# Key-value sums of an attention kernel: the values as stationary side on four column strips, with transposes after them

## The chip, the cores and the metric

The kernel runs on one core of one Trainium2 chip. The metric is the device time of one execution in microseconds (us); lower is better. TensorE (PE, and PEld for its weight loads), VectorE (DVE), ScalarE (ACT), GpSimd (POOL) and SyncE (SP) each run their own program in order and meet through semaphores.

## The reference

A linear-attention layer over 4 sequences of 1024 tokens (width 128, 16 heads of 8, 32 random features for each head), then a mixture of 8 experts with the best 2 for each token. The part that the change touches is the sum over tokens:

```python
q_phi = sorf_phi(q, ...)                        # exp(phi - |q|^2 / 2) / sqrt(32)
k_phi = sorf_phi(k, ...)
S = jnp.einsum('chlm,chld->chmd', k_phi, v)     # per sequence c and head h: 32 x 8
sum_k = jnp.sum(k_phi, axis=2)                  # per sequence and head: 32
numer = jnp.einsum('chlm,chmd->chld', q_phi, S)
denom = jnp.maximum(jnp.einsum('chlm,chm->chl', q_phi, sum_k), EPS)
out = (numer / denom[..., None]) @ w_out.T      # after joining the heads
```

## The kernel before

The attention part works sequence by sequence (index `c`, four of them), each of `NT` = 8 tiles of 128 tokens. Every engine has a function `step(c, prev, cur, nxt)` that is written out by hand: in step `c` it does the sums and outputs of sequence `c` (`cur`), the projections, rotations and key transposes of sequence `c + 1` (`nxt`), and the output projection, layer norms and logits of sequence `c - 1` (`prev`). Step 0 has no `prev`, steps 1 and 2 are one hardware loop with all three, step 3 has no `nxt`. After the steps come the routing (from about 168 us) and 71 expert blocks (from about 235 us), which share nothing with the change but the arrays' space.

The 16 heads form `NG` = 4 groups of 4 heads. For a tile `t`, TensorE computes the key features (`phi_k`, line 710, float16), ScalarE takes their exponential into `kphi` (`features_k`, L502), and `sums(c, t)` (L724) adds `kphi` of the tile, transposed, times `vext` to `S_BANK`. `vext` holds, for each head, 8 values scaled by a factor of the token and the factor itself as a ninth column, so 36 columns a group. `factors` on ScalarE (L530 to L533) writes the factors, `scale_v` on GpSimd (L376) the scaled values. `kphi` is the stationary side: 128 tokens by 128 features of a group; the moving side is 36 columns. A float32 matmul stands in the trace as two loads and two matmuls, so the 4 matmuls of a call are 8 rows.

When the 8 tiles are done, VectorE's `mask_sums` (L1046) copies the sums from PSUM, with the blocks of other heads set to zero, to `s_sb`. TensorE's `outputs(c, 0)` (L750) waits for it (`s_ready`) and for the seventh of eight query features (`phi_q` L736 on TensorE, `features_q` L507 on ScalarE). VectorE's `divide` (L1056 to L1066) follows `outputs`. The order within VectorE's step between the last sums and the first `divide` matters here; it is that of the code:

```python
squares(c + 1, 0); y_statistics(c - 1, 1)
mask_sums(c)
rope(c + 1, 2); read_logits(c - 1, 0); y_normalise(c - 1, 1)
squares(c + 1, 1); rope(c + 1, 3)
divide(c, 0); divide(c, 1)
```

`squares(c + 1, 0)` (L1039) needs ScalarE's `square(c + 1, 0)` (L517), which ScalarE runs right after `features_q(c, 3)`, and that needs TensorE's `phi_q(c, 3)`. `rope` is L1028 and L1034, `read_logits` L1096, `y_normalise` L1013.

Of the kernel before, what the change touches and what calls it, by code (L numbers as in the profile page):

```python
# [65 lines left out]
def sandwich_kernel(nc, x, wqk, wv, wo, sgn1, sgn2, sgn3, scl, gate_w, gate_b, w1, b1, w2, b2,  # L66
# [8 lines left out]
    with ExitStack() as ctx:  # L75
# [48 lines left out]
        ek = sb("ek", [P, NT, NH])  # L124
        v_sb = sb("v_sb", [P, NT, E])
        vext = sb("vext", [P, NT, NG * W])
# [60 lines left out]
        def carve(a, b, dt=F32):  # L187
# [26 lines left out]
            "rt_done", "rt_copied", "pk_done", "ek_done", "s_done", "s_ready", "pq_done", "eq_done",  # L214
# [75 lines left out]
        def _(pool):  # L290
# [81 lines left out]
            def scale_v(c, h):  # L372
# [3 lines left out]
                pool.tensor_tensor(  # L376
                    vext[:, ts, :].rearrange("p t (h d) -> p (t h) d", d=D + 1)[:, :, 0:D],
                    v_sb[:, ts, :].rearrange("p t (h d) -> p (t h) d", d=D),
                    bc(ek[:, ts, :].rearrange("p t h -> p (t h)"), 2, D),
                    ALU.mult).then_inc(S.vext_ready, 1)  # L380
# [114 lines left out]
        def _(act):  # L495
# [30 lines left out]
            def factors(c, h):  # L526
# [4 lines left out]
                act.activation(vext[:, ts, :].rearrange("p t (h d) -> p t h d", d=D + 1)[:, :, :, D],  # L531
                               nrm[:, ts, 1, :], ACT.Exp, scale=-0.5)
                act.activation(ek[:, ts, :], nrm[:, ts, 1, :], ACT.Exp, scale=-0.5).then_inc(S.e_ready, 1)  # L533
# [133 lines left out]
        def _(pe):  # L667
# [46 lines left out]
            def sums(c, t):  # L714
# [8 lines left out]
                for g in range(NG):  # L723
                    ins = pe.matmul(S_BANK[:, W * g:W * g + W], kphi[:, t, P * g:P * g + P],  # L724
                                    vext[:, t, W * g:W * g + W], start=(t == 0 and g == 0), stop=(t == NT - 1),
                                    skip_group_check=True)
                if t == NT - 1:
                    ins.then_inc(S.s_done, 1)

# [61 lines left out]
            def step(c, prev, cur, nxt):  # L791
# [36 lines left out]
                for j in range(2 * NG):  # L828
# [17 lines left out]
                    if nxt and j == 4:  # L846
                        project(c + 1, 3)
                        project_v(c + 1, 1)
                if cur:
                    outputs(c, 0)  # L850
                    outputs(c, 1)
# [131 lines left out]
        def _(dve):  # L983
# [59 lines left out]

            def mask_sums(c):
                dve.wait_ge(S.s_done, c + 1)
                dve.tensor_tensor(s_sb[:, :].rearrange("p (g w) -> p g w", g=NG)[:, :, 0:W],  # L1046
                                  S_BANK[:, 0:NG * W].rearrange("p (g w) -> p g w", g=NG),
                                  bc(sm_sb[:, :], 1, NG), ALU.mult).then_inc(S.s_ready, 1)
# [51 lines left out]
            def step(c, prev, cur, nxt):  # L1100
# [27 lines left out]
                if cur:  # L1128
                    mask_sums(c)
# [8 lines left out]
                if cur:  # L1138
# [368 lines left out]
```

## Time and profile before

| what | value |
|---|---|
| median of 3 runs | 461.32 us (461.32 to 462.39) |
| profiled execution, first to last instruction | 459.5 us |
| around the span (median less span) | 1.8 us |
| mean granted TensorE clock | 0.872 of full speed |
| PE busy | 330.5 us (72%) |
| DVE busy | 285.5 us (62%) |
| POOL busy | 286.1 us (62%) |
| ACT busy | 183.5 us (40%) |

The profile names each group of instructions by line, engine, operation and tiles; a start and a length are in us from the start of the span. "[0.74 <-ACT ...]" behind a row says that the engine sat idle for 0.74 us before it, and what released it. The modelled length of a matmul is longer than its share of the time, since matmuls overlap: what a series of them costs is read from the start of the series to the start of the next.

### The profile page before, as it was taken

How to read it: one execution, taken by the hardware profiler on the slowest of the kernel's cores; microseconds unless marked ns; L12 is line 12 of the kernel's file. 1: busy time of each engine (PE TensorE's matmuls, PEld its weight loads, DVE VectorE, ACT ScalarE, POOL GpSimd, SP SyncE). 2: the span in 40 equal slices, each digit the busy share in tenths (PEclk: the TensorE clock that was granted, in tenths of full speed). 3: DMA queues.
4: the chain of work that ended last, by engine and by line, in shares of the span. 5: the costliest groups of instructions: out<-in, count | busy, mean ns of one | idle time of the engine just before them, and what ended most of it. 6: DMA issues, size and time to landing. Idle time of an engine off the chain costs nothing.

```text
span 459.5 us, 9429 instructions
## 1 busy us (share of the span) xinstructions
PE 330.5 (72%) x2705; PEld 297.5 (65%) x2706; DVE 285.5 (62%) x1075; ACT 183.5 (40%) x337; POOL 286.1 (62%) x344
## 2 busy tenths in 40 slices
PE   1759999999999954014349999999889998884000
PEld 1659798899899853002239998888788887773000
DVE  4674489899896579989854744344443444430792
ACT  1477696778778411003202222222222222221693
POOL 4384365565564129605474777877778777785385
PEclk9959999999999995555559999999999999999555
DMA  6890000100000101000011111111111111221773
GB/s 130 251 276 1 1 1 2 35 12 0 23 23 4 45 1 47 0 0 1 0 41 30 52 50 51 51 51 47 50 51 51 51 51 48 52 52 54 226 219 92
DMA packets 27340, 25.57 MB, mean 56 GB/s; under 512 B 3968, under 2 KB 21968, under 8 KB 27312
## 3 DMA queue, kind: packets, MB, share of 16 engines
q1 hardware_dynamic: 22768, 15.91, 12.3%
q0 software_dynamic: 4544, 9.32, 7.4%
q8 instruction: 14, 0.23, 0.2%
q14 instruction: 14, 0.11, 0.1%
HBM read 16.36 MB, written 8.85 MB: 55 GB/s over the span
## 4 chain that ended last, share of the span: by engine, by line
PE 26%; POOL 23%; DVE 23%; issue 16%; DMA 4%; ACT 3%; SPq 1%; POOLq 1%; DVEq 1%; ACTq 0%
POOL y_rows L466 10%; POOL qphi L460 9%; PE bank L724 4%; PE bank L931 4%; PE bank L943 3%; PE bank L685 3%; DVE xn L1013 2%; PE bank L750 2%; DVE zst L997 2%; DMA qphi<-xn_rows,gat_i 2%; DVE w_sb L1394 2%; POOL rot L363 2%; DVE rot L1291 1%; PE bank L703 1%; PE bank L672 1%
## 5 line engine op out<-in xcount | busy, mean ns | idle before, releaser
L630 ACT ACTIVATE qphi<-bank 128x512 f32<-128x512 f32 x71 | 42.4, 597 | 147.1 <-PE bank L931 147.1
L466 POOL DMA_INDIRECT y_rows<-qphi,sca_i x71 | 70.9, 999 | 21.3 <-issue 19.8
L460 POOL DMA_INDIRECT qphi<-xn_rows,gat_i x71 | 69.9, 984 | 17.0 <-issue 12.1
L931 PEld LDWEIGHTS bank<-qphi,w1c 128*128 128x128 f32 x568 | 76.6, 196 | 2.5
L931 PE MATMUL bank<-qphi,w1c 128*128 128x128 f32 x568 | 76.6, 279 | 0.0
L943 PE MATMUL bank<-w_sb,qphi 128*128 x568 | 75.7, 277 | 0.0
L943 PEld LDWEIGHTS bank<-w_sb,qphi 128*128 128x128 f32 x568 | 69.8, 194 | 0.1
L1338 DVE COPY sca_i<-idx 128x1 uint32 (+1 forms) x71 | 10.9, 154 | 89.9 <-PE bank L948 89.9
L750 PE MATMUL bank<-s_sb,qphi 128*128 128x144 f32 x256 | 34.2, 290 | 1.0 <-DVE att L1066 0.4
L351 POOL TENSOR_TENSOR rot<-rope_sb 128x256 f32<-128x256 f32 x32 | 22.9, 742 | 18.7 <-DVE rope_sb L1034 18.7
L919 PE MATMUL bank<-ident,qphi 128*128 128x128 f32 x71 | 21.6, 304 | 17.6 <-DMA qphi<-xn_rows,gat_i 10.5
L1329 DVE COPY w1c<-w_sb 128x512 f32 x71 | 33.9, 478 | 0.2 <-issue 0.2
L750 PEld LDWEIGHTS bank<-s_sb,qphi 128*128 128x128 f32 x256 | 31.9, 190 | 3.0 <-ACT qphi L507 1.7
L363 POOL TENSOR_TENSOR rot<-rot 128x512 f16<-128x512 f32 x16 | 19.0, 1189 | 23.7 <-ACT rot L522 23.7
L724 PE MATMUL bank<-vext,kphi 128*128 128x36 f32 x256 | 32.7, 274 | 0.0
L724 PEld LDWEIGHTS bank<-vext,kphi 128*128 128x128 f32 x256 | 31.7, 192 | 0.8
L926 PE MATMUL bank<-rope_sb,b_all 128*128 x71 | 27.6, 389 | 4.3 <-issue 2.7
L1327 DVE COPY qphi<-bank 128x128 f32<-128x128 f32 x71 | 20.3, 286 | 15.5 <-PE bank L919 14.2
L433 POOL TENSOR_TENSOR rot<-rot,jtab 128x284 f16<-128x284 f16 x16 | 11.6, 726 | 23.8 <-DVE rot L1292 23.8
L703 PE MATMUL bank<-ident,rot 128*128 128x128 f16 x256 | 21.3, 231 | 6.5 <-POOL rot L363 6.5
L919 PEld LDWEIGHTS bank<-ident,qphi 128*128 128x128 f32 x71 | 10.1, 142 | 24.4 <-DMA qphi<-xn_rows,gat_i 16.5
L672 PE MATMUL bank<-ident,xn 128*128 128x128 f32 x64 | 11.7, 316 | 19.0 <-DVE xn L1013 18.8
(178 smaller groups left out, 711.3 us busy)
## 6 DMA issues: line engine op xcount, KB each, us to landing
w_sb<-in_w SPq DMA_DIRECT2D x1, 2048.0 KB, 9.6
xn_rows<-xn SPq DMA_DIRECT2D x8, 256.0 KB, 2.3
kphi<-y_rows SPq DMA_DIRECT2D x8, 256.0 KB, 3.3
w_sb<-y_rows SPq DMA_DIRECT2D x8, 256.0 KB, 4.1
out<-w_sb SPq DMA_DIRECT2D x8, 256.0 KB, 2.3
qphi<-xn_rows,gat_i POOLq DMA_INDIRECT x71, 2.6
y_rows<-qphi,sca_i POOLq DMA_INDIRECT x71, 2.3
x_sb<-in_x SPq DMA_DIRECT2D x1, 512.0 KB, 3.9
```

The source lines that it names most:

```text
L363: pool.tensor_tensor(parts[:, :, 1, :], rot[:, p % 2, :].rearrange("p (b x) -> p b x", x=2 * GH), parts[:, :, 0, :], ALU.subtract).then_in ...
L460: pool.indirect_dma_start(out=xg[:, i + j, :], out_offset=None, in_=xn_d, in_offset=bass.IndirectOffsetOnAxis(ap=gat_i[:, i + j:i + j + 1] ...
L466: pool.indirect_dma_start(out=y_d, out_offset=bass.IndirectOffsetOnAxis(ap=sca_i[:, k:k + 1], axis=0), in_=y_sb[:, k, :], in_offset=None). ...
L630: act.activation(hid[:, (i - 1) % 2, :], H_BANK[(i - 1) % 2][:, :], ACT.Relu)\
L703: ins = pe.transpose(dst[:, at:at + P], rot4[:, 2 * p + t, 1 - q, g, :, :].rearrange("p s x -> p (s x)"), ident16[:, :])
L724: ins = pe.matmul(S_BANK[:, W * g:W * g + W], kphi[:, t, P * g:P * g + P], vext[:, t, W * g:W * g + W], start=(t == 0 and g == 0), stop=(t ...
L750: ins = pe.matmul(PHI_BANK[n % 2][:, NG * W * i:NG * W * i + NG * W], qphi[:, g, P * t:P * t + P], s_sb[:, NG * W * g:NG * W * g + NG * W] ...
L919: pe.transpose(XG_BANK[q][:, 0:E], xg[:, i, :], ident[:, :]).then_inc(S.xg_done, 1)
L926: pe.matmul(H_BANK[q][:, :], b1_all[:, :], sel1[:, bass.ds(e, 1), :, :].rearrange("p o c t -> p (o c t)"), start=True, stop=False, skip_gr ...
L931: ins = pe.matmul(dst, w1c[:, q, P * c:P * c + P], xgT[:, q, :], start=False, stop=True, skip_group_check=True)
L943: pe.matmul(dst[:, 0:E], hid[:, q, P * c:P * c + P], w2_sb[:, bass.ds(e, 1), c, :].rearrange("p o f -> p (o f)"), start=(c == 0), stop=Fal ...
L1329: dve.tensor_copy(w1c[:, q, :], w1_sb[:, bass.ds(e, 1), :].rearrange("p o f -> p (o f)"))\
```

## The change

The sides of the sums are exchanged. The scaled values of a group (4 heads of 8, 32 columns) become the stationary side and `kphi` of the group (128 columns) the moving one. The result of group `g` goes to partitions 32g to 32g+31 of `S_BANK`, so each matmul uses one of four column strips of the array, 32 columns wide. The sums of the factors, which were the ninth column, take four matmuls of their own: `ek` is now written for each of the 128 columns instead of each of the 16 heads. A call of `sums` has 8 matmuls instead of 4. The sums now lie with values on partitions and features along the columns, and `outputs` still wants them the other way: VectorE copies the 256 columns to `st_sb` (`copy_sums`), TensorE transposes them in two pieces into the other half of `S_BANK` (`sum_transposes`), and `mask_sums`, now in two instructions, reads them from there. `mask_sums` moves behind `rope(c + 1, 3)`. ScalarE's two small exponentials (16 heads by 4 tiles each) become one of 512 columns.

```diff
-        ek = sb("ek", [P, NT, NH])
+        ek = sb("ek", [P, NT, E])
         v_sb = sb("v_sb", [P, NT, E])
-        vext = sb("vext", [P, NT, NG * W])
+        vs = sb("vs", [P, NT, E])
+        st_sb = sb("st_sb", [P, 2 * P])
...
-                pool.tensor_tensor(
-                    vext[:, ts, :].rearrange("p t (h d) -> p (t h) d", d=D + 1)[:, :, 0:D],
-                    v_sb[:, ts, :].rearrange("p t (h d) -> p (t h) d", d=D),
-                    bc(ek[:, ts, :].rearrange("p t h -> p (t h)"), 2, D),
-                    ALU.mult).then_inc(S.vext_ready, 1)
+                pool.tensor_tensor(vs[:, ts, :], v_sb[:, ts, :], ek[:, ts, :], ALU.mult).then_inc(S.vext_ready, 1)
...
-                act.activation(vext[:, ts, :].rearrange("p t (h d) -> p t h d", d=D + 1)[:, :, :, D],
-                               nrm[:, ts, 1, :], ACT.Exp, scale=-0.5)
-                act.activation(ek[:, ts, :], nrm[:, ts, 1, :], ACT.Exp, scale=-0.5).then_inc(S.e_ready, 1)
+                act.activation(ek[:, ts, :].rearrange("p t (h d) -> p t h d", d=D), bc(nrm[:, ts, 1, :], 3, D),
+                               ACT.Exp, scale=-0.5).then_inc(S.e_ready, 1)
...
-                for g in range(NG):
-                    ins = pe.matmul(S_BANK[:, W * g:W * g + W], kphi[:, t, P * g:P * g + P],
-                                    vext[:, t, W * g:W * g + W], start=(t == 0 and g == 0), stop=(t == NT - 1),
-                                    skip_group_check=True)
+                for k in range(2):
+                    for g in range(NG):
+                        weights = (ek if k else vs)[:, t, HG * D * g:HG * D * g + HG * D]
+                        ins = pe.matmul(S_BANK[HG * D * g:HG * D * g + HG * D, P * k:P * k + P], weights,
+                                        kphi[:, t, P * g:P * g + P], start=(t == 0 and k == 0),
+                                        stop=(t == NT - 1), skip_group_check=True)
...
+            def sum_transposes(c):
+
+                pe.wait_ge(S.st_copied, c + 1)
+                transposes(S_BANK[:, 2 * P:4 * P], [st_sb[:, P * k:P * k + P] for k in range(2)], S.stt_done)
...
+                    if cur and j == 5:
+                        sum_transposes(c)
...
+            def copy_sums(c):
+                dve.wait_ge(S.s_done, c + 1)
+                if not (isinstance(c, int) and c == 0):
+                    dve.wait_ge(S.stt_done, c)
+                dve.tensor_copy(st_sb[:, :], S_BANK[:, 0:2 * P]).then_inc(S.st_copied, 1)
+
             def mask_sums(c):
-                dve.wait_ge(S.s_done, c + 1)
-                dve.tensor_tensor(s_sb[:, :].rearrange("p (g w) -> p g w", g=NG)[:, :, 0:W],
-                                  S_BANK[:, 0:NG * W].rearrange("p (g w) -> p g w", g=NG),
-                                  bc(sm_sb[:, :], 1, NG), ALU.mult).then_inc(S.s_ready, 1)
+                dve.wait_ge(S.stt_done, c + 1)
+                if not (isinstance(c, int) and c == 0):
+                    dve.wait_ge(S.nu_done, 4 * c)
+                dst = s_sb[:, :].rearrange("p (g w) -> p g w", g=NG)[:, :, 0:W]\
+                    .rearrange("p g (h d) -> p g h d", d=D + 1)
+                src = S_BANK[:, 2 * P:4 * P].rearrange("p (k g h d) -> p k g h d", k=2, g=NG, d=D)
+                mask = sm_sb[:, :].rearrange("p (h d) -> p h d", d=D + 1)
+                dve.tensor_tensor(dst[:, :, :, 0:D], src[:, 0], bc(mask[:, :, 0:D], 1, NG), ALU.mult)
+                dve.tensor_tensor(dst[:, :, :, D], src[:, 1, :, :, 0], bc(mask[:, :, D], 1, NG),
+                                  ALU.mult).then_inc(S.s_ready, 1)
...
                 if cur:
-                    mask_sums(c)
+                    copy_sums(c)
...
                 if cur:
+                    mask_sums(c)
                     divide(c, 0)
```

VectorE's program of the loop (steps 1 and 2), from the write of `s_sb` to the first wait of `divide` (L1052), before:

```order
L1046 TENSOR_TENSOR s_sb<-bank,sm_sb 128x4x36
L1022 REGISTER_ALU
L1028 TENSOR_TENSOR rope_sb<-bank,cos_sb 128x512
L1034 TENSOR_TENSOR rope_sb<-bank,sin_sb 128x4x64 x2
L1096 ISA
L1096 TENSOR_TENSOR logit<-bank,gb_sb 128x32
L1013 TENSOR_SCALAR xn<-x_sb,ymv,yr 128x128 x4
L1039 TENSOR_REDUCE nrm<-sq 128x64
L1022 REGISTER_ALU
L1028 TENSOR_TENSOR rope_sb<-bank,cos_sb 128x512
L1034 TENSOR_TENSOR rope_sb<-bank,sin_sb 128x4x64 x2
L1052 ISA
```

The changed kernel, whose line numbers differ, at the end of the same stretch, from `y_normalise` (L1018) to `divide` (L1073); its copy to `st_sb` (L1053) stands where L1046 stood:

```order
L1018 TENSOR_SCALAR xn<-x_sb,ymv,yr 128x128 x4
L1044 TENSOR_REDUCE nrm<-sq 128x64
L1027 REGISTER_ALU
L1033 TENSOR_TENSOR rope_sb<-bank,cos_sb 128x512
L1039 TENSOR_TENSOR rope_sb<-bank,sin_sb 128x4x64 x2
L1058 REGISTER_ALU
L1063 TENSOR_TENSOR s_sb<-bank,sm_sb 128x4x4x8
L1064 TENSOR_TENSOR s_sb<-bank,sm_sb 128x4x4
L1069 REGISTER_ALU
L1073 ISA
L1073 SCALAR_TENSOR_TENSOR den<-bank,eq_all 128x32
```

The write of `s_sb` (L1063 and L1064) has moved behind both `rope` calls, the logits, the four normalising instructions and a reduction, and stands just ahead of `divide`. TensorE's program of the loop, from `phi_q(c, 4)` (L736) to `outputs(c, 0)` and `outputs(c, 1)` (L750, 16 matmuls), before:

```order
L736 MATMUL bank<-qT,sorf 128x512
L683 REGISTER_ALU
L685 MATMUL bank<-wqk_sb,xT 128x256 x2
L693 MATMUL bank<-wv_sb,xT 128x128 x4
L736 MATMUL bank<-qT,sorf 128x512 x3
L750 MATMUL bank<-s_sb,qphi 128x144 x16
L672 MATMUL bank<-ident,xn 128x128 x4
```

and in the changed kernel, where L739 is `phi_q` and L753 `outputs`:

```order
L739 MATMUL bank<-qT,sorf 128x512
L679 REGISTER_ALU
L681 MATMUL bank<-wqk_sb,xT 128x256 x2
L689 MATMUL bank<-wv_sb,xT 128x128 x4
L739 MATMUL bank<-qT,sorf 128x512
L668 MATMUL bank<-ident,st_sb 128x128 x2
L739 MATMUL bank<-qT,sorf 128x512 x2
L753 MATMUL bank<-s_sb,qphi 128x144 x16
L668 MATMUL bank<-ident,xn 128x128 x4
```

The two transposes of `st_sb` have come between `phi_q(c, 5)` and the last two `phi_q`, and `outputs` is behind all of them. TensorE's step 0 around `sums(0, 5)` and `sums(0, 6)` (L724), before:

```order
L685 MATMUL bank<-wqk_sb,xT 128x256 x2
L710 MATMUL bank<-sorf,kT 128x128 x4
L724 MATMUL bank<-vext,kphi 128x36 x4
L685 MATMUL bank<-wqk_sb,xT 128x256 x2
L736 MATMUL bank<-qT,sorf 128x512
L724 MATMUL bank<-vext,kphi 128x36 x4
L693 MATMUL bank<-wv_sb,xT 128x128 x4
```

and in the changed kernel, where L722 is `sums`:

```order
L681 MATMUL bank<-wqk_sb,xT 128x256 x2
L706 MATMUL bank<-sorf,kT 128x128 x4
L722 MATMUL bank<-kphi,vs 32x128 x4
L722 MATMUL bank<-kphi,ek 32x128 x4
L681 MATMUL bank<-wqk_sb,xT 128x256 x2
L739 MATMUL bank<-qT,sorf 128x512
L722 MATMUL bank<-kphi,vs 32x128 x4
L722 MATMUL bank<-kphi,ek 32x128 x4
L689 MATMUL bank<-wv_sb,xT 128x128 x4
```

Each call has two rows of four matmuls that move 128 columns into 32 partitions, in the order of the strips, in place of one row of four that move 36 columns.

## Rows read from the trace of the kernel before

**Rows 1.** The page: busy time, share of the span and instructions of each engine.

```profile
PE 330.5 (72%) x2705; PEld 297.5 (65%) x2706; DVE 285.5 (62%) x1075; ACT 183.5 (40%) x337; POOL 286.1 (62%) x344
```

**Rows 2.** Windows: stretch, length, busy us of each engine, granted clock, DMA.

```profile
60.00:90.00 30.00, 28.28 (x263) 25.84 (x261) 26.32 (x107) 23.81 (x43) 16.84 (x17) 1.00 0.04 11
90.00:120.00 30.00, 29.63 (x287) 28.13 (x286) 28.52 (x105) 21.56 (x37) 17.50 (x19) 1.00 0.06 18
```

**Rows 3.** Timeline of PE, 107.2 to 109.5 us: start, length, engine, line.

```profile
107.24 0.38 PE L710 MATMUL bank<-sorf,kT 128*128 128x128 f16 x4
107.46 1.03 PE L724 MATMUL bank<-vext,kphi 128*128 128x36 f32 x8
108.33 1.14 PE L762 MATMUL bank<-wo_sb,attT 128*128 128x128 f32 x8
109.30 0.39 PE L710 MATMUL bank<-sorf,kT 128*128 128x128 f16 x4
```

**Rows 4.** Timeline of DVE in step 1, 85.5 to 92.3 us.

```profile
85.57 0.69 DVE L1039 TENSOR_REDUCE nrm<-sq 128x64 f32<-128x512 f32 x1 [1.93 <-ACT sq L517]
...
87.66 0.29 DVE L1046 TENSOR_TENSOR s_sb<-bank,sm_sb 128x144 f32<-128x144 f32 x1
87.88 0.68 DVE L1028 TENSOR_TENSOR rope_sb<-bank,cos_sb 128x512 f32<-128x512 f32 x1
...
91.45 0.74 DVE L1034 TENSOR_TENSOR rope_sb<-bank,sin_sb 128x256 f32<-128x256 f32 x2
92.11 0.18 DVE L1056 SCALAR_TENSOR_TENSOR den<-bank,eq_all 128x32 f32<-128x32 f32 x1
```

**Rows 5.** Timeline of PE in step 1, 84 to 93 us.

```profile
84.01 0.38 PE L736 MATMUL bank<-qT,sorf 128*128 128x512 f16 x1
...
87.00 0.59 PE L736 MATMUL bank<-qT,sorf 128*128 128x512 f16 x2
88.34 0.39 PE L736 MATMUL bank<-qT,sorf 128*128 128x512 f16 x1 [0.74 <-ACT qphi L507]
88.83 4.19 PE L750 MATMUL bank<-s_sb,qphi 128*128 128x144 f32 x32
92.85 0.60 PE L672 MATMUL bank<-ident,xn 128*128 128x128 f32 x4
```

**Rows 6.** Timeline of PE: first outputs of steps 0, 2, 3; `phi_q` 3 of step 2.

```profile
53.45 4.19 PE L750 MATMUL bank<-s_sb,qphi 128*128 128x144 f32 x32
...
120.22 0.38 PE L736 MATMUL bank<-qT,sorf 128*128 128x512 f16 x1
...
125.05 4.19 PE L750 MATMUL bank<-s_sb,qphi 128*128 128x144 f32 x32
...
154.81 4.19 PE L750 MATMUL bank<-s_sb,qphi 128*128 128x144 f32 x32 [0.20 <-ACT qphi L507]
```

**Rows 7.** Timeline of DVE: first divides of steps 0 and 2, `y_normalise` of step 3.

```profile
56.41 0.18 DVE L1056 SCALAR_TENSOR_TENSOR den<-bank,eq_all 128x32 f32<-128x32 f32 x1
...
128.33 0.18 DVE L1056 SCALAR_TENSOR_TENSOR den<-bank,eq_all 128x32 f32<-128x32 f32 x1
...
153.88 1.12 DVE L1013 TENSOR_SCALAR xn<-x_sb,ymv,yr 128x128 f32<-128x128 f32 x4 [0.83 <-POOL yr L342]
```

**Rows 8.** Timeline of PEld in the set-up, where the array's form changes.

```profile
12.42 0.28 PEld L769 LDWEIGHTS bank<-qphi,had_sb 64*64 64x64 f32 x2 [1.53 <-DVE qphi L1168]
13.04 0.50 PEld L685 LDWEIGHTS bank<-wqk_sb,xT 128*128 128x128 f32 x2 [0.33 <-issue]
...
25.01 1.78 PEld L775 LDWEIGHTS bank<-had_sb,qphi 64*128 64x128 f32 x8 [0.20 <-issue]
```

**Rows 9.** Windows around a rise and a fall of the clock.

```profile
34.00:34.50 0.50, 0.50 (x9) 0.50 (x7) 0.00 (x0) 0.50 (x2) 0.50 (x1) 0.69 0.00 0
...
168.00:170.00 2.00, 0.00 (x0) 0.00 (x0) 1.91 (x12) 0.00 (x0) 0.73 (x2) 1.00 0.00 0
170.00:171.00 1.00, 0.00 (x0) 0.00 (x0) 1.00 (x4) 0.00 (x0) 0.74 (x2) 0.92 0.03 8
171.00:172.00 1.00, 0.00 (x0) 0.00 (x0) 1.00 (x4) 0.00 (x0) 1.00 (x1) 0.50 0.00 0
```

**Rows 10.** Timeline of PE, 31.5 us: start of the unbroken work before that rise.

```profile
31.53 1.01 PE L703 MATMUL bank<-ident,rot 128*128 128x128 f16 x8 [1.32 <-POOL rot L363]
```

More of the change, by code:

```diff
@@ L213, in sandwich_kernel @@
             "rot_ready", "sq_done", "nrm_ready", "e_ready", "v_copied", "vext_ready",
-            "rt_done", "rt_copied", "pk_done", "ek_done", "s_done", "s_ready", "pq_done", "eq_done",
+            "rt_done", "rt_copied", "pk_done", "ek_done", "s_done", "st_copied", "stt_done", "s_ready", "pq_done", "eq_done",
             "nu_done", "nu_read", "at_done", "at_copied", "z_done", "z_read", "z_var",
```

## Prediction

> **What bounds the kernel now.** The page comes first [rows 1]: no engine is busy for more than 72% of the whole, so the stage has to be looked at. The windows of the attention steps [rows 2] show TensorE busy for 28.3 and 29.6 of 30 us at the full clock, and VectorE for 26.3 and 28.5. TensorE sets the pace there and VectorE follows by a hair. In the timeline of PE [rows 5] the only waits near the outputs are fractions of a microsecond, for ScalarE's exponentials. The period of the loop, from the first outputs of step 1 to those of step 2, is 125.05 - 88.83 = 36.22 us [rows 5, 6]. VectorE goes the same round in 128.33 - 92.11 = 36.22 us [rows 4, 7], in which its one large wait is 1.93 us, for ScalarE's square [rows 4].
>
> **The calls of `sums`, 32 in all.** A call takes 108.33 - 107.46 = 0.87 us for 8 rows, 0.109 us a row [rows 3]. The out projection next to it moves 128 columns instead of 36 and has 8 rows in 0.97 us, 0.121 a row. So what a row costs now is its load of 128 columns, and the 36 moving ones come for nothing. The change swaps that: 8 matmuls, thus 16 rows, each moving 128 columns behind a small load. No row shows a strip of 32 columns, so the cost is bounded from both sides.
> - Four strips fully side by side: 16 rows at 0.109 over four, 0.44 us, 0.43 less than now.
> - None side by side: 16 rows at 0.109 to 0.121, 1.74 to 1.94 us, 0.87 to 1.07 more, 28 to 34 us over 32 calls.
> - Between: the two rows of one float32 matmul use the same strip and go one behind the other; instructions start in order, so only the second row of one matmul can lie beside the first row of the next. Eight times one row, 0.87 to 0.97 us. The float16 features point to the same size: 4 load and matmul pairs in 0.22 us [rows 3], 0.055 a pair, and 16 pairs at that pace are 0.88 us even if the array did them for nothing.
>
> I take the last, 0.92 us, 0.05 more than now: +1.6 us.
>
> The Trainium skill (TensorE: Matmul & The Clock Gate, Part 3) says that matmuls on different column tiles run concurrently and reports 2.38 times for three of them; by it a call would come near the first bound, and that is a rival below.
>
> **Change of the array's form.** Each call stands between matmuls that use all 128 columns, so the form changes twice a call, 64 times. The trace has changes in the set-up: ahead of the first load in the new form PEld sits idle for 0.33 and 0.20 us with no releaser but its own issue [rows 8], where loads of one form overlap the matmuls before them. The second was at half clock, where 0.20 would be 0.10 at full. Bounds 0 and 0.33; I take 0.15, near the lower of the two rows: 64 x 0.15 = 9.6 us.
>
> The Trainium skill (TensorEngine Tiling (Array Packing), Key Properties) says that changing the tiling mode drains the engine. The trace agrees in kind, with those 0.20 and 0.33 us.
>
> **The place of `mask_sums`.** This is the surest term. Before, VectorE wrote `s_sb` at 87.66 and `outputs(1, 0)` began at 88.83, held by ScalarE alone [rows 4, 5]. Now the write stands behind the second `rope`, where the first `divide` starts: 92.11 [rows 4]. Added on VectorE ahead of TensorE's release: the copy of 256 columns, as one L1034 of the same width ((92.11 - 91.45)/2 = 0.33) in place of the 0.22 of L1046 (87.88 - 87.66), so +0.11; two masks, 0.22 and at most as much again, 0.35 together; about 0.09 from write to matmul. That is 0.55. With everything else in place the first outputs would start at 92.66 instead of 88.83. By steps [rows 4 to 7]:
> - step 0: 56.41 + 0.55 - 53.45 = 3.51
> - step 1: 92.11 + 0.55 - 88.83 = 3.83
> - step 2: 128.33 + 0.55 - 125.05 = 3.83
> - step 3, with no rope: `y_normalise` ends at 155.00, + 0.35 + 0.09 - 154.81 = 0.63
>
> Sum 11.8 us. Can a faster or slower TensorE absorb it? Hardly: the run of VectorE's work that ends in the mask begins with the square that ScalarE does right after `features_q(c, 3)`. From `phi_q(1, 3)` at 84.01 to 88.83 were 4.82 us; to 92.66 they are 8.65, wherever 84.01 lies. Behind the stalled `outputs(c, 0)` stand the second outputs, the rotations' transposes and all of the next step's features, and `divide` waits for it on VectorE, about 2 us in which that engine now has nothing (32 rows in 92.85 - 88.83 = 4.02, half of them for the first outputs [rows 5]).
>
> **The clock.** TensorE has nothing between the last `phi_q` (start 88.34, some 0.5 later by the transposes) and 92.66, about 3.5 us, in steps 0, 1 and 2. After the last projection at 168.0 it is idle and the granted clock, 1.00 until 170, is 0.50 by 171: 1.2 instead of 2.4 GHz after about 2.9 us without work [rows 9]. It came back at 34.3, 2.8 us after unbroken work began at 31.53 [rows 9, 10]. If each stall does this, some 3 us of work at half speed cost 1.5 us each: +4.5 us (0 if the clock holds).
>
> **At nothing.** The two transposes stand in the stall; before the stall they wait for the copy (about 88.0, when `phi_q(1, 5)` of 87.00 is through [rows 5]) and hold the last two `phi_q` back by under 1 us, which the 3.8 us cover; without that cover it would be about 1 us a step. ScalarE's 512 columns instead of two times 64 and GpSimd's multiply without broadcast are of lengths that these engines do now, and both have room (23.8 and 21.6, 16.8 and 17.5 of 30 us [rows 2]).
>
> **Sum.** 1.6 + 9.6 + 11.8 + 4.5 = 27.5 us on the 459.5 of the profiled execution, 487.0; the median lies 1.8 higher, so 488.8, about 489 us.
>
> **The rivals.**
> - *The strips don't run side by side.* For it: the two rows of one matmul can't, and nothing in the trace shows an overlap. 28 to 34 us for the calls in place of 1.6: 515 to 521; without the changes of form 506 to 512.
> - *All four side by side.* Against it: the order of the rows in float32 and the 0.055 us a pair. A call is 0.44 plus two changes of form, 0.74; 32 times 0.13 saved is 4 us, less 11.8 and 4.5 to pay: 474. With free changes of form the stall still stands; about 465.
> - *Not slower.* Only with both at once in one mechanism: strips that load and stream freely, so that a call costs 0.44 us and a change of form nothing, and a clock that holds. TensorE would gain 3.4 us a step. But in the loop VectorE's own round then decides: 36.22 - 1.93 (wait gone) + 0.46 (copy and masks) + 2.1 (idle until the first outputs are there) = 36.85, +0.6 a step twice; step 0 -3.4 + 3.5, step 3 -3.4 + 0.6. Sum -1.5: 460. It decides at a call of 0.44 us and no less than that saved in each; above 0.5 us it is slower again.
> - *The stall is smaller than read*, since other work of VectorE goes faster or waits less: 4 to 6 us less, 483; it lies within the range of the first case below and is counted there.
>
> **How the numbers follow.** Pairwise overlap with the stall (476 to 497, with or without the clock and with 0 to 0.25 us a change of form): 0.42, and 489 is its sum. Strips in series (505 to 521): 0.27. Four strips with the stall (464 to 475): 0.22. Not slower: 0.07. Something dearer than all these: 0.02. The range 464 to 517 leaves out the top of the series case and the not slower one, some 0.18. Against 0.3% of 461.3 (1.4 us, about what a measurement of this kernel can tell from no change): faster 0.04, within 0.04, slower 0.92.
>
> **What would show it.** A call of `sums` from its start to the next line: 0.9 plus 0.3 for pairwise, 1.7 and more in series, 0.5 to 0.7 for four strips. The first outputs wait for VectorE (the mask) by 3 to 4 us in steps 0 to 2 and under 1 us in step 3. A gap of 0.1 to 0.3 us on PEld at both ends of a call. The granted clock below 1.00 in the stalls. Routing and expert blocks as long as before. The prediction is wrong if the first outputs of steps 1 and 2 don't wait for the mask, or if a call takes under 0.6 us.

## The result and the profile after

| | before | changed |
|---|---|---|
| median | 461.32 us (460.98 to 462.39, 4 runs) | 477.14 us (476.73 to 477.87, 4 runs) |
| span of the profiled execution | 459.5 us | 476.1 us |
| mean granted TensorE clock | 0.872 | 0.849 |
| first outputs of steps 0, 1, 2, 3 begin at | 53.5, 88.8, 125.1, 154.8 us | 56.1, 95.7, 136.7, 168.3 us |
| period of the loop | 36.22 us | 41.05 us |

The ratio is 1.0342 with a 95% interval of 1.0323 to 1.0361: the changed kernel is 15.8 us slower. The forecast was 489 with a range of 464 to 517; the direction and the range hold, the size was put at 27.5 us of span and is 16.6. At the start of step 3's outputs the changed kernel is 13.5 us behind, at the last output projection 15.1 (its row starts at 181.92 against 166.83), at the first expert block 16.5 (253.7 against 237.2); the expert blocks add nothing.

The 1.4 us of the routing, between the last two of these points, are not the change's. The last transposes of `xn` before the routing, in the kernel before and in e1, which has the old sums:

```profile
181.17 1.09 PE L672 MATMUL bank<-ident,xn 128*128 128x128 f32 x4 [1.09 <-DVE xn L1013]
...
215.41 1.09 PE L672 MATMUL bank<-ident,xn 128*128 128x128 f32 x4 [5.14 <-DVE xn L1013]
```

From the start of the last output projection to the first expert block the profiled execution of the kernel before takes 70.4 us, the changed kernel 71.8, and e1, e7 and e10, all three with the old sums, 71.8, 71.7 and 71.8. The wait of 5.14 us for VectorE is in all of these but not in the kernel before, which has 1.09. So 15.1 us of the 16.6 belong to the attention part; how many of the executions behind the medians have the longer wait is not known.

Some executions of the kernel before, of e1 and of e10 have about 13 us more ahead of step 0; medians and ratios of the experiments leave them out, and of the profiled executions of e1 and e10, which are two of them, only distances from step 0 on are used.

The page of the changed kernel, busy time of each engine:

```profile
PE 333.5 (70%) x2969; PEld 289.6 (61%) x2970; DVE 286.4 (60%) x1083; ACT 185.8 (39%) x329; POOL 287.4 (60%) x344
```

Against [rows 1] TensorE has 264 more instructions and 3 us more of busy time, and no other engine has 3 us more. So most of the 15.1 us are not work: they are time in which TensorE has none, or has it at half clock. Where that is, two windows show (length, busy us of PE, PEld, DVE, ACT and POOL, granted clock, DMA share, GB/s):

```profile
60.00:90.00 30.00, 28.93 (x352) 24.17 (x350) 26.33 (x104) 22.07 (x35) 14.79 (x16) 1.00 0.04 10
90.00:120.00 30.00, 24.72 (x273) 22.14 (x274) 22.76 (x92) 20.81 (x33) 14.64 (x15) 0.89 0.03 10
```

The first is as [rows 2]; in the second PE has 24.72 us in place of 29.63, and the clock is 0.89. The timeline of PE in step 1 names the place:

```profile
89.83 0.38 PE L739 MATMUL bank<-qT,sorf 128*128 128x512 f16 x1
90.95 0.44 PE L668 MATMUL bank<-ident,st_sb 128*128 128x128 f32 x2 [0.74 <-DVE st_sb L1053]
91.23 0.59 PE L739 MATMUL bank<-qT,sorf 128*128 128x512 f16 x2
95.66 6.28 PE L753 MATMUL bank<-s_sb,qphi 128*128 128x144 f32 x32 [3.84 <-DVE s_sb L1064]
101.78 0.60 PE L668 MATMUL bank<-ident,xn 128*128 128x128 f32 x4
```

The first outputs (L753) wait 3.84 us for VectorE's second mask, and then the two outputs take 101.78 - 95.66 = 6.12 us where they took 92.85 - 88.83 = 4.02 [rows 5]. Steps 0, 2 and 3:

```profile
56.07 5.61 PE L753 MATMUL bank<-s_sb,qphi 128*128 128x144 f32 x32 [3.57 <-DVE s_sb L1064]
...
136.71 6.23 PE L753 MATMUL bank<-s_sb,qphi 128*128 128x144 f32 x32 [3.84 <-DVE s_sb L1064]
...
168.27 5.82 PE L753 MATMUL bank<-s_sb,qphi 128*128 128x144 f32 x32 [1.43 <-DVE s_sb L1064]
```

The waits come to 12.68 us. The lengths of the 32 rows, 4.19 in each of the four steps before [rows 5, 6], are now 5.61, 6.28, 6.23 and 5.82: 7.2 us more in all. The windows of step 1 tell why:

```profile
92.00:93.00 1.00, 0.00 (x0) 0.00 (x0) 1.00 (x6) 1.00 (x3) 0.00 (x0) 1.00 0.00 0
93.00:94.00 1.00, 0.00 (x0) 0.00 (x0) 1.00 (x4) 1.00 (x2) 0.00 (x0) 0.58 0.00 0
94.00:95.00 1.00, 0.00 (x0) 0.00 (x0) 1.00 (x3) 0.19 (x1) 0.73 (x1) 0.50 0.59 174
99.00:100.00 1.00, 1.00 (x6) 1.00 (x6) 0.00 (x0) 0.00 (x0) 0.62 (x1) 0.50 0.00 0
100.00:101.00 1.00, 1.00 (x10) 1.00 (x9) 0.90 (x4) 0.00 (x0) 0.00 (x0) 1.00 0.00 0
```

PE has nothing from about 91.8 on. The granted clock is 1.00 until 93, 0.50 by 94, which is 1.2 instead of 2.4 GHz, and comes back at 100, 4.3 us after work began again. In a microsecond at 0.50 six matmuls fit, at 1.00 ten.

The same stretch on VectorE:

```profile
90.49 0.41 DVE L1053 COPY st_sb<-bank 128x256 f32<-128x256 f32 x1
90.82 0.67 DVE L1033 TENSOR_TENSOR rope_sb<-bank,cos_sb 128x512 f32<-128x512 f32 x1
...
94.48 0.75 DVE L1039 TENSOR_TENSOR rope_sb<-bank,sin_sb 128x256 f32<-128x256 f32 x2
95.14 0.28 DVE L1063 TENSOR_TENSOR s_sb<-bank,sm_sb 128x128 f32<-128x128 f32 x1
95.34 0.18 DVE L1064 TENSOR_TENSOR s_sb<-bank,sm_sb 128x16 f32<-128x16 f32 x1
100.00 0.19 DVE L1073 SCALAR_TENSOR_TENSOR den<-bank,eq_all 128x32 f32<-128x32 f32 x1 [4.49 <-PE bank L753]
```

It works without a gap from the copy to the masks, 5 us, and then has itself nothing for 4.49 us, until the outputs are there: each engine waits for the other in turn. The last thing to read is a call of `sums`, in the timeline of PE:

```profile
71.09 0.38 PE L706 MATMUL bank<-sorf,kT 128*128 128x128 f16 x4
71.40 0.43 PE L722 MATMUL bank<-kphi,vs 128*32 128x128 f32 x8
71.64 0.40 PE L722 MATMUL bank<-kphi,ek 128*32 128x128 f32 x8
71.98 0.62 PE L699 MATMUL bank<-ident,rot 128*128 128x128 f16 x8
```

Eight rows in 0.24 us, the other eight in 0.34 including the way out of the form. The features ahead of it (L706) take 0.31 until the call starts, where they took 0.22 [rows 3]: 0.09 for the way in, and 0.34 - 0.24 = 0.10 for the way out. Features and call together are 0.89 us, before 107.24 to 108.33 = 1.09 [rows 3]. **A call is 0.20 us cheaper than before, changes of form included.** That holds for the 24 calls that follow key features; the 8 behind a `phi_q` took 0.81 us and not 0.87 before, and are 0.14 cheaper. Together that is 5.9 us over 32. The weight loads of the same call, timeline of PEld:

```profile
71.06 0.24 PEld L706 LDWEIGHTS bank<-sorf,kT 128*128 128x128 f16 x4
71.40 0.16 PEld L722 LDWEIGHTS bank<-kphi,vs 128*32 128x32 f32 x8
71.54 0.24 PEld L722 LDWEIGHTS bank<-kphi,ek 128*32 128x32 f32 x8
71.97 0.45 PEld L699 LDWEIGHTS bank<-ident,rot 128*128 128x128 f16 x8 [0.20 <-ACT qT L534]
```

PEld has nothing from 71.30 to 71.40 and from 71.78 to 71.97, 0.10 and 0.19 us: the changes of form, with matmuls still running under them. The single records show how the strips go: the loads of the four strips start 7 ns apart, their matmuls too. In the first strip the loads start at 71.400, 71.428, 71.536 and 71.646 and the matmuls at 71.401, 71.535, 71.644 and 71.753; from the second on, a strip takes a load and a matmul every 0.11 us.

### The profile page after: what moved, and what is told of

It is laid out like the page before. It is cut to its first block, busy times and chain, and to the rows that moved or that the text cites. A ratio compares the mean times of both kernels' runs of the same rounds, so it can differ in the third digit from the quotient of the medians.

```text
span 476.1 us, 9963 instructions
## 1 busy us (share of the span) xinstructions
PE 333.5 (70%) x2969; PEld 289.6 (61%) x2970; DVE 286.4 (60%) x1083; ACT 185.8 (39%) x329; POOL 287.4 (60%) x344
## 4 chain that ended last, share of the span: by engine, by line
PE 31%; DVE 23%; POOL 22%; issue 15%; ACT 4%; DMA 3%; POOLq 1%; DVEq 1%; SPq 0%; ACTq 0%
POOL y_rows L463 9%; POOL qphi L457 9%; PE bank L753 8%; PE bank L936 4%; DVE xn L1018 4%; PE bank L948 3%; PE bank L681 3%; DVE zst L1002 2%; PE bank L722 2%; DVE w_sb L1412 2%; PE bank L699 2%; PE bank L668 2%; DMA qphi<-xn_rows,gat_i 1%; PE bank L765 1%; DVE rot L1309 1%
## 5 line engine op out<-in xcount | busy, mean ns | idle before, releaser
L753 PE MATMUL bank<-s_sb,qphi 128*128 128x144 f32 x256 | 41.1, 327 | 12.7 <-DVE s_sb L1064 12.7
L753 PEld LDWEIGHTS bank<-s_sb,qphi 128*128 128x128 f32 x256 | 39.3, 226 | 14.2 <-issue 12.4
L1347 DVE COPY w1c<-w_sb 128x512 f32 x71 | 35.1, 494 | 0.2 <-issue 0.2
L1345 DVE COPY qphi<-bank 128x128 f32<-128x128 f32 x71 | 20.3, 285 | 16.2 <-PE bank L924 12.7
L913 PE MATMUL bank<-rot 128*128 128x142 f16 x64 | 10.1, 313 | 20.9 <-POOL rot L430 20.9
L668 PEld LDWEIGHTS bank<-ident,xn 128*128 128x128 f32 x64 | 8.1, 160 | 25.1 <-issue 14.1
```

The costliest lines, as they stand in the source:

```text
L668: ins = pe.transpose(dst[:, P * i:P * i + P], src, ident[:, :])
L753: ins = pe.matmul(PHI_BANK[n % 2][:, NG * W * i:NG * W * i + NG * W], qphi[:, g, P * t:P * t + P], s_sb[:, NG * W * g:NG * W * g + NG * W] ...
L1347: dve.tensor_copy(w1c[:, q, :], w1_sb[:, bass.ds(e, 1), :].rearrange("p o f -> p (o f)"))\
```

## The experiments

Eleven kernels. All ratios are to the kernel before, on the same chip. The changed kernel, e1 to e4, e5 to e8 and e9 to e11 were measured at different times, the last three groups on three chips, so between groups the ratios compare better than the medians.

| run | median | ratio, 95% interval | span | period |
|---|---|---|---|---|
| changed kernel | 477.14 | 1.0342 [1.0323, 1.0361] | 476.1 | 41.05 |
| e1 before, mask late | 480.18 | 1.0371 [1.0323, 1.0420] | | 41.3 |
| e2 changed, mask early | 462.63 | 1.0000 [0.9981, 1.0019] | 461.0 | 36.79 |
| e3 changed, stall filled | 470.59 | 1.0170 [1.0119, 1.0221] | 468.6 | 38.9 |
| e4 changed, other order of strips | 478.38 | 1.0341 [1.0281, 1.0401] | 476.3 | 41.0 |
| e5 = e2, copy on ScalarE | 462.23 | 0.9982 [0.9963, 1.0001] | 460.2 | 36.27 |
| e6 = e5, calls in pairs | 462.08 | 0.9978 [0.9946, 1.0009] | 460.7 | 36.7 |
| e7 before, less on VectorE | 461.49 | 0.9972 [0.9939, 1.0004] | 460.2 | 35.89 |
| e8 = e5, less on VectorE | 459.95 | 0.9932 [0.9901, 0.9964] | 457.4 | 34.94 |
| e9 = e5, statistics ahead | 459.65 | 0.9923 [0.9895, 0.9952] | 459.1 | 34.94 |
| e10 before, statistics ahead | 463.00 | 0.9993 [0.9972, 1.0014] | | 35.90 |
| e11 = e9, calls in pairs | 458.55 | 0.9910 [0.9880, 0.9941] | 455.7 | 34.90 |

### e1: the kernel before with the mask in its late place

```diff
-                if cur:
-                    mask_sums(c)
                 if nxt:
                     rope(c + 1, 2)
...
                     rope(c + 1, 3)
                 if cur:
+                    mask_sums(c)
                     divide(c, 0)
```

> The kernel before with one edit: VectorE's write of s_sb (mask_sums) moved behind rope(c + 1, 3), as in the changed kernel; sums, strips and transposes as before. Theory (the late mask and the clock it lets fall cost the time, the calls of sums give some back): the first outputs wait about 3.3 to 3.8 us in steps 0 to 2 and about 1 us in step 3, the granted clock falls to 0.50 in each stall, and the kernel is slower than the changed one by what the calls gain there, 32 x 0.20 = 6.4 us: about 483 us (480 to 485). Rival (the calls gain nothing at the end, since ScalarE and VectorE pace those stretches): as long as the changed kernel, 477 us. Rival (most of the loss comes from the strips and the transposes): 466 us or less.

Measured 480.18 us, a ratio of 1.0371, some 17 us above the kernel before. Its sums are the old ones; the stall is there, in the timeline of PE in its step 1:

```profile
110.17 6.61 PE L750 MATMUL bank<-s_sb,qphi 128*128 128x144 f32 x32 [3.67 <-DVE s_sb L1046]
```

The place of one VectorE instruction is enough for a loss as large as the whole. The changed kernel is 1.3 us (by the ratios) to 3 us (by the medians) faster than e1, and the two intervals overlap: what the strips, with their copy, transposes and masks, bring here is small and not shown to be more than nothing. The result lies between the two figures expected.

### e2: the changed kernel with the mask in an early place

```diff
                 if nxt:
                     rope(c + 1, 2)
+                if cur:
+                    mask_sums(c)
                 if prev:
                     read_logits(c - 1, 0)
...
                     rope(c + 1, 3)
                 if cur:
-                    mask_sums(c)
                     divide(c, 0)
```

> The changed kernel with one edit: mask_sums moved up behind rope(c + 1, 2). Theory: copy, transposes and mask are done about when ScalarE's seventh exponential is, the stall of the first outputs falls from 3.6 to 3.8 us to under 0.8 us, the clock stays at 1.00, and what is left is the gain of the calls: 461.3 - 6.4 + about 2 for the copy's wait and VectorE's added 0.5 us a step, 457 us (454 to 460), faster than before. Rival (VectorE's and ScalarE's rounds give the time when TensorE gets faster): 460 to 463 us, no change from before. Rival (strips cost elsewhere): above 465 us.

Ratio 1.0000, within 0.19% either way: with the place undone nothing is left of the loss, and nothing is seen of the 5.9 us that the calls save. The timeline of PE:

```profile
70.55 0.38 PE L706 MATMUL bank<-sorf,kT 128*128 128x128 f16 x4 [0.44 <-ACT kphi L499]
...
71.94 1.15 PE L765 MATMUL bank<-wo_sb,attT 128*128 128x128 f32 x8 [0.43 <-DVE z_sb L1018]
...
89.52 4.16 PE L753 MATMUL bank<-s_sb,qphi 128*128 128x144 f32 x32 [0.77 <-DVE s_sb L1064]
```

TensorE gets through its part sooner and waits for ScalarE and VectorE, 0.4 us here and 0.8 there. Of VectorE the window of 90 to 120 us has

```profile
90.00:120.00 30.00, 28.70 (x356) 24.35 (x355) 28.60 (x104) 22.15 (x36) 17.16 (x18) 1.00 0.06 18
```

28.60 of 30 us busy; it was 28.52 before [rows 2], with TensorE at 29.63, now 28.70. The prediction had VectorE behind TensorE "by a hair". The rival of the expectation holds.

### e3: work in the stall

```diff
+                if cur and nxt:
+                    pe.wait_ge(S.v_copied, 2 * c + 4)
+                    for _ in range(16):
+                        pe.matmul(V_BANK[:, :], sorf[:, 0, :], qT[:, 0, 0:512], start=True, stop=True)
                 if cur:
                     outputs(c, 0)
                     outputs(c, 1)
```

> The changed kernel with 16 added float16 matmuls of 512 columns just ahead of outputs(c, 0) in steps 0 to 2, written to a bank that nobody reads at that time; they take about 3.5 us, less than the stall of 3.6 to 3.8 us, and feed no result. Theory (the idle stall lets the clock fall, and outputs 0 and 1 then take 5.6 to 6.3 us instead of 4.2): the clock stays at 1.00 in steps 0 to 2, outputs 0 and 1 take 4.2 us there, and the kernel takes 477.1 - 1.4 - 2.1 - 2.0 = 471.6 us (470 to 474). Rival (the clock costs nothing at the end, since VectorE's divides or ScalarE set the time behind the stall): 477 us.

Timeline of PE, read to 96 us, so that the outputs are cut off there:

```profile
91.01 3.62 PE L857 MATMUL bank<-qT,sorf 128*128 128x512 f16 x16
95.01 1.22 PE L753 MATMUL bank<-s_sb,qphi 128*128 128x144 f32 x8 [0.39 <-DVE s_sb L1068]
```

Sixteen matmuls whose result nobody reads fill the stall. The windows of the same kernel:

```profile
92.00:93.00 1.00, 1.00 (x7) 0.44 (x5) 1.00 (x4) 1.00 (x3) 0.00 (x0) 1.00 0.00 0
94.00:95.00 1.00, 0.63 (x3) 0.12 (x2) 0.87 (x4) 0.00 (x0) 1.00 (x2) 1.00 0.66 192
98.00:99.00 1.00, 1.00 (x10) 1.00 (x9) 0.96 (x2) 0.00 (x0) 0.99 (x1) 1.00 0.00 0
```

The clock stays at 1.00, the outputs are back at 4.16 us, in steps 0, 2 and 3 as well, and the kernel is 6.6 us faster than the changed one by the medians, 470.59 against 477.14, and 7.9 by the ratios. The stall itself is as it was: the mask is still what the outputs wait for. So 6.6 to 7.9 us of the loss are the clock, as the 7.2 read from the lengths, and about 8 us (470.59 - 462.63) are the late mask itself. One part is not tied to the stall: in step 3, where this edit adds nothing and the wait is the same 1.43 us, the outputs take 4.16 us here and 5.82 in the changed kernel.

### e4: the two matmuls of a strip one behind the other

```diff
-                for k in range(2):
-                    for g in range(NG):
+                for g in range(NG):
+                    for k in range(2):
```

> The changed kernel with the loops over strips (g) and over values and factors (k) exchanged in sums, so that two matmuls (four rows) in a row go to one strip. Theory (a row may not start before the row ahead of it, so strips overlap only where neighbours in the order lie on different strips): a call takes 13 times 0.107 = 1.4 us instead of 0.49, and the kernel gets slower by up to 32 x 0.9 = 29 us, about 500 us. Rival (each strip takes its own rows whatever the order): 0.49 us a call, 477 us.

Timeline of PE, a call in the loop:

```profile
72.12 0.38 PE L706 MATMUL bank<-sorf,kT 128*128 128x128 f16 x4
72.44 0.45 PE L722 MATMUL bank<-kphi,vs 128*32 128x128 f32 x8
72.68 0.42 PE L722 MATMUL bank<-kphi,ek 128*32 128x128 f32 x8
73.03 0.62 PE L699 MATMUL bank<-ident,rot 128*128 128x128 f16 x8
```

The call takes 0.59 us where it took 0.58, and the time does not move (ratio 1.0341 against 1.0342). Four rows of one strip in succession do not hold the other strips up. That refutes the reasoning by which the prediction arrived at 0.92 us a call, "instructions start in order, so only the second row of one matmul can lie beside the first row of the next".

### e5: the copy on ScalarE

```diff
+                act.activation(st_sb[:, :], S_BANK[:, 0:2 * P], ACT.Copy).then_inc(S.st_copied, 1)
-                dve.tensor_copy(st_sb[:, :], S_BANK[:, 0:2 * P]).then_inc(S.st_copied, 1)
```

ScalarE does it behind `features_q(c, 4)`; all else is e2.

> The changed kernel with the mask early (behind rope(c + 1, 2), as in the run mask_early) and copy_sums on ScalarE, right behind features_q(c, 4), instead of on VectorE. Theory (with the stall gone VectorE's round sets the period of the loop, 36.8 us in that run against 36.2 before): VectorE gives up 0.33 us a step and the 0.74 us wait of the transposes for the copy goes, so about 1 to 1.5 us less than mask_early, 460 to 461 us against 461.3 before: a ratio of 0.997. Rival (TensorE still sets it, and the calls' 0.20 us are eaten by changes of form): no change from mask_early, ratio 1.000.

Timeline of PE in step 1, where the lines stand 7 higher than in the changed kernel:

```profile
87.06 0.44 PE L675 MATMUL bank<-ident,st_sb 128*128 128x128 f32 x2
...
88.10 0.39 PE L746 MATMUL bank<-qT,sorf 128*128 128x512 f16 x1 [0.39 <-ACT qphi L504]
89.26 4.16 PE L760 MATMUL bank<-s_sb,qphi 128*128 128x144 f32 x32 [0.78 <-ACT qphi L504]
```

The transposes no longer wait for the copy (0.74 us in the changed kernel), and the outputs of step 1 no longer for the mask but for ScalarE's features (those of step 2 still wait 0.78 us for the mask). The median is 0.4 us below e2's and the interval touches 1: at the edge of what can be told.

### e6: calls in pairs

`sums` of two tiles are issued together, so the form changes 32 times and not 64; the rest is e5.

```diff
-                        if t >= 2:
-                            sums(c, t - 2)
+                        if t >= 3 and t % 2:
+                            sums(c, t - 3)
+                            sums(c, t - 2)
```

> The run copy_on_scalar with the calls of sums made two at a time (sums(t - 3) and sums(t - 2) at odd t, sums 6 and 7 behind phi_q 1), so the array changes its form 32 times instead of 64. Theory (a change of form costs 0.09 us: loads come 0.09 us late at either end of a call): two calls in one take 1.07 us from the last row ahead instead of 1.33, TensorE's work falls by 16 x 0.18 = 2.9 us, but the time stays within 1 us of copy_on_scalar since VectorE sets it. Rival (TensorE sets it): 3 us less.

Timeline of PE, two calls between features (L713) and transposes (L675):

```profile
73.36 0.39 PE L713 MATMUL bank<-sorf,kT 128*128 128x128 f16 x4
73.68 0.43 PE L729 MATMUL bank<-kphi,vs 128*32 128x128 f32 x8
...
74.14 0.40 PE L729 MATMUL bank<-kphi,vs 128*32 128x128 f32 x8
74.36 0.40 PE L729 MATMUL bank<-kphi,ek 128*32 128x128 f32 x8
74.69 1.09 PE L675 MATMUL bank<-ident,xn 128*128 128x128 f32 x5
```

This separates a call from its changes of form: 74.14 - 73.68 = 0.46 us for 16 rows. The first bound of the prediction, four strips side by side, was 0.44. A change is about 0.1 us. Yet no time is gained (462.08 against 462.23, and a period of 36.7 against 36.27).

### e7 and e8: less work on VectorE

Both leave out 3 of every 4 tiles of the first layer norm's statistics for sequences 1 to 3, so their output is not the reference's; e7 is the kernel before, e8 is e5.

```diff
-                        statistics(x_tiles(c + 1, h), bst, mv, vpe, h, S.ln1_var)
+                        statistics(x_tiles(c + 1, h), bst, mv, vpe, h, S.ln1_var, first=3)
```

> The kernel before with less work on VectorE: of the first layer norm's statistics of sequences 1 to 3 only one tile of four is computed (0.86 us less a half, 1.7 us less a step in steps 0 to 2; the statistics of the other three tiles stay those of sequence 0, so the result is not the reference's). Theory (TensorE sets the pace of the kernel before, VectorE follows by a hair): TensorE's waits for it were 0.4 to 0.5 us a step, so 0.5 to 1.5 us less in all, about 460 us. Rival (VectorE sets it): 1.7 us a step, 456 to 457 us.

> The run copy_on_scalar (strips, mask early, copy on ScalarE) with the same work left out on VectorE (only one tile of four in the first layer norm's statistics of sequences 1 to 3; the result is not the reference's). Theory (the calls' gain of 0.20 us each is there, but VectorE's round hides it): with VectorE relieved the strips show it, 456 to 457 us, 3 to 4 us under the run before_light_vector. Rival (strips gain nothing in sum): the same as before_light_vector.

The period falls from 36.22 to 35.89 us in the kernel before and from 36.27 to 34.94 in that with strips. The same relief is worth 0.3 us a period to the one and 1.3 to the other: VectorE bound the second and hardly the first. The intervals of the two ratios overlap, so it is the periods that carry this.

### e9 and e10: the same relief with nothing left out

The statistics and powers of sequences 2 and 3 need only the input, and are computed in step 0; e9 is e5 with this, e10 the kernel before with it.

```diff
                 if nxt and isinstance(c, int) and c == 0:
+                    for h in range(2, 2 * NC - 2):
+                        statistics(x_tiles(c + 1 + h // 2, h % 2), bst, mv, vpe, 2 * c + 2 + h, S.ln1_var)
```

> The run copy_on_scalar (strips, mask early, copy on ScalarE) with the first layer norm's statistics of sequences 2 and 3 and their reciprocal roots computed in step 0, where VectorE sat idle for 5.1 us, instead of in the loop; nothing is left out. VectorE's work in the loop falls by 2.9 us a step, GpSimd's by 2.0. Theory (VectorE's round hides the calls' gain): the period of the loop falls from 36.2 us to 34.5 or less in both loop steps, 3 to 4 us in all against copy_on_scalar, less about 0.5 for step 0: 458.5 us, ratio to before 0.993, faster than both kernels. Rival (TensorE and ScalarE set the loop anyway): 461 to 462 us.

> The kernel before with the same statistics moved into step 0; nothing is left out. Theory (TensorE sets the kernel before, so relief of VectorE shows little): at most 1 us less than before, ratio 0.998 to 1.001, so strips_stats_ahead stays 2 to 3 us ahead of it. Rival (the gain of the pair of edits is the statistics' alone): the same as strips_stats_ahead.

The first outputs of steps 1 and 2 of e9, timeline of PE, the first cut off by the end of the stretch read, and then its window of 90 to 120 us:

```profile
88.23 4.04 PE L762 MATMUL bank<-s_sb,qphi 128*128 128x144 f32 x31 [0.77 <-ACT qphi L506]
123.17 4.16 PE L762 MATMUL bank<-s_sb,qphi 128*128 128x144 f32 x32 [0.77 <-ACT qphi L506]
```

```profile
90.00:120.00 30.00, 29.61 (x363) 25.60 (x362) 25.26 (x84) 23.13 (x37) 16.93 (x18) 1.00 0.06 18
```

VectorE is down to 25.26 us busy, TensorE up to 29.61 again, and the period is 123.17 - 88.23 = 34.94. The ratio is 0.9923, and 0.9993 for the kernel before with the same edit; these intervals do not overlap. By the medians, on one chip, that is 3.4 us, and by the periods 35.90 - 34.94 = 0.96 us of the 1.5 that the 8 calls of a step save. The strips are a gain of about 0.7% once the mask stands early, the copy is on ScalarE and VectorE has room.

### e11: e9 with calls in pairs

> The run strips_stats_ahead with the calls of sums made two at a time (half the changes of form). Theory: with VectorE out of the way, 16 x 0.18 = 2.9 us less work of TensorE shows in part: 1 to 2 us under strips_stats_ahead. Rival (ScalarE's exponentials and copies set the pace of the first half of a step, and pairs only delay the sums): no change within 0.5 us.

458.55 us, ratio 0.9910, the fastest median of all. Its interval overlaps that of e9, and e9's profiled execution had the clock fall in step 3, e11's not; so the gain of the pairs, 1.1 us by the medians, is not shown. In the loop there is none: the period is 34.90 us against 34.94, as it also was in e8 with a smaller relief of VectorE. There neither the calls nor VectorE set it any more; the first outputs of e8, e9 and e11 wait 0.77 us for ScalarE's query features, so the rival is nearer than the theory.

## Why the prediction was partly right

**The place of `mask_sums`: right.** Forecast as delays 3.51, 3.83, 3.83 and 0.63 us, 11.8 in all; read as waits 3.57, 3.84, 3.84 and 1.43, 12.7. VectorE's copy takes 90.82 - 90.49 = 0.33 as costed, the first mask 0.20. In step 3 the wait is longer than forecast and the delay is not. Timeline of DVE there:

```profile
166.72 1.11 DVE L1018 TENSOR_SCALAR xn<-x_sb,ymv,yr 128x128 f32<-128x128 f32 x4 [0.70 <-POOL yr L343]
167.75 0.28 DVE L1063 TENSOR_TENSOR s_sb<-bank,sm_sb 128x128 f32<-128x128 f32 x1
```

The mask follows `y_normalise` at once, and from the start of `y_normalise` to the outputs are 168.27 - 166.72 = 1.55 us, before 154.81 - 153.88 = 0.93 [rows 6, 7]: 0.62 more, where 0.63 was forecast. TensorE, with its cheaper calls, came there sooner and waits longer. e1 shows that this edit alone makes a slowdown of this size, e2 that without it there is none.

**The clock: right in kind, too small.** Forecast 1.5 us in three steps, 4.5; the lengths of the outputs give 1.42, 2.09, 2.04 and 1.63, 7.2 us, and e3 6.6 to 7.9. Two things were missed. The clock came back 4.3 us after the work began in place of the 2.8 read in the set-up [rows 9, 10], so all of the first outputs runs at half speed. And step 3 loses it too, though not by this change for certain: e7, with the old sums, the mask in its early place and a wait of 0.20 us, has outputs of 5.86 us in step 3 as well.

**The failed step: the calls and their changes of form.** Forecast +0.05 us a call and 9.6 us for the changes, together +11.2; measured -5.9. Two errors:
- The matmuls of a call were taken to overlap only in pairs, 0.92 us. They run four abreast, 0.46 (e6), and their order does not matter (e4). The Trainium skill (TensorE: Matmul & The Clock Gate, Part 3) says that matmuls on different column tiles run concurrently, and the trace agrees: 8 rows in 0.24 us, where 8 rows one behind the other take 0.87 [rows 3]. The prediction set this aside for an argument from the order of the rows that no row of the trace supported. It also used the 0.055 us of a float16 pair as if it were a floor for issuing; 16 pairs in 0.46 us are 0.029 each.
- A change of form was put at 0.15 from two idle gaps of PEld in the set-up [rows 8]. It costs 0.09 to 0.10. The gaps on PEld are there as forecast, 0.10 and 0.19 us, but a gap between loads is not all lost, since matmuls run under it: the price is read from the starts of the matmuls.

The same page says, in Part 3, that a load overlaps a running matmul only when their row groups differ. Here all strips use all 128 rows. In the first strip the loads of 71.428, 71.536 and 71.646 are 0.109 to 0.110 us long, so each follows the last without a gap, and the matmuls of 71.535 and 71.644 run beside a load. On different column strips, and within one, the trace shows the overlap; here the measurement decides.

**What hides the rest.** The terms as measured are -5.9 + 12.7 + 7.2 = 14.0 us; at the last output projection the changed kernel is 15.1 behind. This sum is rough, since a wait that appears can take the place of one that was there. The difference of 1.1 us is a part of the calls' gain that does not arrive (the other 1.4 us of the span are the routing's). With the mask early none of the gain is seen (e2). The prediction named the reason in its rival "not slower", where VectorE's own round takes over at 36.85 us; e2 has a period of 36.79. The kind of limit was right, the nearness of the two figures is luck: 36.85 counts 2.1 us of idle time behind the late mask, which e2 does not have. It left it out of the sum, where the calls were a loss and nothing was to be hidden.

**The rivals.** Strips in series (515 to 521) falls with the 0.46 us. "All four side by side" with the stall gave 474, and 465 without cost for the form; it is the case that happened, 3 us short, mostly by the clock. The forecast's own case, pairwise overlap, did not happen, though the result of 477.14 lies in its stretch of 476 to 497: that is luck, made by a smaller cost of the calls and a larger one of the clock. "Not slower" failed at the clock, which fell in all four steps, and at the change of form, which is not free, though its call of 0.44 us was nearly met. What was said to show the steps did show them: the wait of 3 to 4 us in steps 0 to 2, the granted clock in the stall, gaps on PEld at both ends of a call. By its last sign, a call under 0.6 us, the prediction was wrong: the call takes 0.58 with the way out. It missed the wait of under 1 us in step 3.

Still open: how the hidden gain divides between VectorE and ScalarE (e2 shows waits for both), what sets the period of 34.9 us once VectorE is relieved (the waits point to ScalarE, no run relieves it), and whether e11 beats e9.

## What to carry to other kernels

The place of a short instruction in a busy engine's order can cost far more than the rewrite that it comes with: ask what stands ahead of it, who waits for it, and what the wait does to the waiting engine's clock. Before a saving is counted, compare the busy time of the next engine in the same stretch: here, with a margin of 1.1 us in 30, a gain of 5.9 us did not show, and 3.4 of it appeared when that engine was relieved. Matmuls that are set by the load of their weights are cheap on four column strips, even in float32.

## What the hardware did that was not expected

- Four strips of 32 columns with float32: 16 rows in 0.46 us, each load 0.106 to 0.110 us long, 7 ns between the strips' starts (13 in e4); the order in the program between strips or within one makes no difference (0.59 against 0.58 us for a call with the way out).
- Changing the form of the array costs 0.09 us on the way in and 0.10 on the way out at full clock, read on the matmuls; between the loads there are 0.10 and 0.19 us. The Trainium skill (TensorEngine Tiling (Array Packing), Key Properties) says that a change of mode drains the engine; these 0.1 us are what a change costs here.
- The clock fell by 94 us with PE idle from about 91.8, and returned after 4.3 us of work, where the set-up had 2.8. In step 3 an idle time of 1.43 us went with a fall in the changed kernel (5.82 us for the outputs) and not in e3 (4.16 us, after the same 1.43); in e7 it fell after a wait of 0.20 (5.86 us). The wait alone does not decide it.
